# Reordering the first tile's routing, low parts and up products, and moving one context product to VectorE

## The edit

On the matmul engine the first tile's order changes: after the second tile's front transposes and the third group's high products come the first group's transposes of h, one up product, the second group's low products, two more up products, and then the third group's low products. On VectorE the second tile's context product (GpSimd's before) stands ahead of the first tile's routing, the second group's four low parts behind its scaling, and the third group's scaling behind the second tile's quotients. ScalarE's order follows; one high part moves ahead of the first tile's `norm_hi`. There are three more warming matmuls.

```diff
             def transpose_front(t):
-                if t == 1:
-                    pe.wait_ge(pv_pool_done, 1)
-                else:
-                    pe.wait_ge(pv_done, t + 1)
+                pe.wait_ge(pv_done, parts_to(t))
...
                 for c in range(NC):
-                    if g == NG - 1 and c == NC // 2:
+                    if t >= 1 and g == NG - 1 and c == NC // 2:
                         transpose_h(t, 0)
...
             add_y0(1)
-            keep_warm(6)
+            keep_warm(9)
...
             down_low(0, 0)
             down_rest(0, 1)
-            down_low(0, 1)
             transpose_front(1)
             down_high(0, 2)
             down_rest(0, 2)
+            transpose_h(0, 0)
+            up_plain(0, 0)
+            down_low(0, 1)
+            up_plain(0, 1)
+            up_plain(0, 2)
             down_low(0, 2)
             transpose_h(0, 1)
+            transpose_shares(0)
...
                 if t == 0:
-                    for i in range(PER_G):
-                        up_plain(t, i)
-                    transpose_shares(t)
-                    transpose_h(t, 2)
                     up_plain(t, 3)
                     up_plain(t, 4)
                     transpose_y(t + 1)
                     up_plain(t, 5)
+                    transpose_h(t, 2)
                     transpose_front(t + 2)
...
             down_high(2, 1)
+            down_high(1, 0)
             norm_hi(0)
-            down_high(1, 0)
             down_high(1, 1)
             exp_k(1)
             keep_x1()
             nc.scalar.preload_act_table_set(GELU_TANH)
             gelu(0, 0)
             gate_tanh(0)
-            gelu(0, 1)
             scan_copy(1, 0)
-            scale_h(0, 1)
+            scan_copy(1, 1)
             h_out(0, 0)
-            scan_copy(1, 1)
             act.wait_ge(bu_in, 16)
             act.wait_ge(bu_zero, 1)
             nc.scalar.activation(bu[0:KB, :], bu_raw[:, :], ACT.Copy).then_inc(bu_hi_done, 1)
+            gelu(0, 1)
+            scale_h(0, 1)
+            h_out(0, 1)
             gelu(0, 2)
             nc.scalar.preload_act_table_set(LN_EXP)
             reciprocals(1, 0)
-            h_out(0, 1)
             reciprocals(1, 1)
...
             down_low(0, 3)
-            for c in range(NC):
-                down_low(1, c)
+            weigh_ctx(1)
             routing(0)
             shares(0)
             scale(0, 0)
+            for c in range(NC):
+                down_low(1, c)
             carry(1)
...
             present(1, 1)
-            scale(0, 2)
             quotient(1, 0)
             quotient(1, 1)
+            scale(0, 2)
             weigh_ctx(2)
...
-            pool.wait_ge(rows_in[0], 16)
-            pool.wait_ge(p_done, parts_to(1))
-            pool.wait_ge(wd_lo_pool_done, 1)
-            Q.tensor_tensor(cv(1), cv(1), pk[:, 1, :], ALU.mult).then_inc(pv_pool_done, 1)
```

More of the change, by code:

```diff
@@ L188, in build @@
         p_done, pT_half = sem("p_done"), sem("pT_half")
-        pv_done, pv_pool_done, pT_done = sem("pv_done"), sem("pv_pool_done"), sem("pT_done")
+        pv_done, pT_done = sem("pv_done"), sem("pT_done")
         sc_done, carry_done, scan_done, nd_done = sem("sc_done"), sem("carry_done"), sem("scan_done"), sem("nd_done")
@@ L1066, in _ @@
             shift1(2)
-            pool.wait_ge(pv_pool_done, 1)
+            pool.wait_ge(wd_lo_pool_done, 1)
             pool.wait_ge(bu_hi_done, 1)
             pool.wait_ge(parts_step, 2)
-            pool.wait_ge(pv_done, 3)
+            pool.wait_ge(pv_done, parts_to(2))
             Q.tensor_tensor(bu[KB // 2:KB, :], bu_raw[KB // 2:KB, :], bu[KB // 2:KB, :].bitcast(F32),
```

## What the kernel has to compute

```python
x = x + tanh(g_xattn) * wkv(time_decay, time_first, k=layernorm(x), v=ctx)
n = layernorm(x)
probs = softmax(n @ gate_w.T); rw, sel = top_k(probs, 2); rw = rw / rw.sum()
combine = zeros(T, 8).at[rows, sel].add(rw)
down = einsum('td,ebd->teb', n, wd) + bd
h = gelu(down) * combine[:, :, None]
out = einsum('teb,edb->td', h, wu) + combine @ bu + gelu(n @ ws_d.T + bs_d) @ ws_u.T + bs_u
x = x + tanh(g_ffn) * out
```

## Where the time went without the edit

| | before |
|---|---|
| time, median of 3 | 95.51 us (95.49 to 95.75) |
| profiled execution: time / span of its slowest core | 96.18 us / 94.1 us |
| matmul engine busy | 85.6 us (91%) |
| VectorE busy | 70.8 us (75%) |
| ScalarE busy | 56.5 us (60%) |
| GpSimd busy | 17.9 us (19%) |
| share of the chain that ended last | matmul engine 60%, DMA 16%, VectorE 10%, ScalarE 7% |

### Profiler output for the unedited kernel

The page is one execution under the profiler, slowest core; times in us unless marked ns, Lnnn a source line. Parts: engine busy times, 40 slices in busy tenths (PEclk is TensorE's granted clock), DMA queues, the critical chain, the costliest instruction groups (busy, mean ns, idle before and its releaser), DMA issues.

```text
span 94.1 us, 1382 instructions; the slowest of 8 cores (92.8 to 94.1 us)
## 1 busy us (share of the span) xinstructions
PE 85.6 (91%) x435; PEld 65.4 (70%) x435; DVE 70.8 (75%) x170; ACT 56.5 (60%) x119; POOL 17.9 (19%) x44
## 2 busy tenths in 40 slices
PE   5969988699969889999999999999999999999960
PEld 5958977469957245579984574999644569997830
DVE  5455997999897989698999859869867894647230
ACT  5067989199757997663689965647996322251000
POOL 4062423766133004303200020001000100200000
PEclk9999999999999999999999999999999999999999
DMA  1999999999700491000020000001100002000003
GB/s 21 262 190 285 288 310 308 313 352 265 170 26 0 105 395 61 0 0 7 0 112 0 0 0 0 0 0 57 61 0 0 0 3 112 0 0 0 0 0 112
DMA packets 2616, 8.97 MB, mean 95 GB/s; under 512 B 343, under 2 KB 626, under 8 KB 2610
## 3 DMA queue, kind: packets, MB, share of 16 engines
q1 hardware_dynamic: 2402, 8.10, 27.4%
q0 software_dynamic: 208, 0.80, 4.2%
HBM read 7.05 MB, written 1.05 MB: 86 GB/s over the span
## 4 chain that ended last, share of the span: by engine, by line
PE 60%; DMA 16%; DVE 10%; ACT 7%; issue 2%; POOL 1%; DVEq 0%; POOLq 0%; ACTq 0%
PE up_ps L402 20%; DMA wd_lo<-wd_raw 13%; PE down_ps L356 7%; PE down_ps L342 7%; PE down_ps L335 7%; PE hT_ps L375 4%; DMA row<-rows 3%; PE front_ps L255 3%; DVE nd L763 3%; ACT nd L520 3%; DVE nd L772 2%; PE up_ps L424 2%; PE up_ps L415 2%; PE up_ps L418 2%; PE down_ps L317 2%
## 5 line engine op out<-in xcount | busy, mean ns | idle before, releaser
L402 PE MATMUL up_ps<-wu_raw,h_all 128*128 128x512 f32 x54 | 25.7, 598 | 0.2 <-ACT h_all L571 0.2
L402 PEld LDWEIGHTS up_ps<-wu_raw,h_all 128*128 128x128 f32 x54 | 9.4, 190 | 7.6 <-issue 6.2
L356 PE MATMUL down_ps<-wd_lo,n_hi 128*128 128x384 f32 (+1 forms) x48 | 11.6, 350 | 0.7 <-DMA wd_lo<-wd_raw 0.7
L558 ACT ACTIVATE act_h<-down_ps 128x384 f32<-128x384 f32 x12 | 5.9, 491 | 10.6 <-DVE lg L831 7.3
L763 DVE TENSOR_TENSOR_SCAN nd<-decay_row,nd 128x516 f32<-128x516 f32 x8 | 9.9, 1243 | 2.1 <-ACT nd L520 1.9
L335 PE MATMUL down_ps<-wd_hi,n_hi 128*128 128x384 f32 (+1 forms) x48 | 11.0, 350 | 0.1
L342 PE MATMUL down_ps<-wd_hi,n_lo 128*128 128x384 f32 (+1 forms) x48 | 10.6, 343 | 0.0
L335 PEld LDWEIGHTS down_ps<-wd_hi,n_hi 128*128 128x128 f32 x48 | 8.2, 188 | 2.4 <-issue 2.3
L356 PEld LDWEIGHTS down_ps<-wd_lo,n_hi 128*128 128x128 f32 x48 | 8.4, 188 | 1.2 <-DMA wd_lo<-wd_raw 1.1
L342 PEld LDWEIGHTS down_ps<-wd_hi,n_lo 128*128 128x128 f32 x48 | 8.3, 188 | 0.6 <-DVE n_lo L823 0.5
L520 ACT ACTIVATE nd<-front_ps,s_old 128x256 f32<-128x256 f32 x16 | 6.5, 474 | 1.3 <-PE front_ps L255 1.3
(11 more groups left out here) (118 smaller groups left out, 155.6 us busy)
## 6 DMA issues: line engine op xcount, KB each, us to landing
wu_raw<-w_up SPq DMA_DIRECT2D x3, 768.0 KB, 15.8
wd_raw<-w_down SPq DMA_DIRECT2D x2, 768.0 KB, 11.4
row<-rows SPq DMA_DIRECT2D x3, 512.0 KB, 11.1
wd_raw<-w_down SPq DMA_DIRECT2D x1, 784.0 KB, 7.4
wd_lo<-wd_raw POOLq DMA_DIRECT2D x1, 768.0 KB, 12.2
out<-row SPq DMA_DIRECT2D x3, 256.0 KB, 2.0
row<-rows SPq DMA_DIRECT2D x1, 336.0 KB, 4.2
row<-rows SPq DMA_DIRECT2D x1, 256.0 KB, 3.2
```

Of the source, the lines that this page charges most:

```text
L356: nc.tensor.matmul(acc, n_hi[:, c, :], wd_at(wd_lo, g, c), start=False, stop=False)
L402: mm = nc.tensor.matmul(up_ps[:, :], h_all[:, i, :], wu_raw[:, i, :], start=(i == 0), stop=(i == NH - 1))
L558: nc.scalar.activation(act_h[:, g, :, :].rearrange("p i b -> p (i b)"), down_ps[:, g, at:at + GROUP_H], ACT.Gelu).then_inc(gelu_done, 1)
```

## Timing with the edit

Slower: a run takes 4.8% more time than it did.

The kernel became slower: 100.06 us median (99.86 to 100.74) against 95.62 us (95.49 to 95.75) for the kernel before, a ratio of 1.048 (95% interval 1.043 to 1.053), or 4.4 us. The profiled execution took 99.86 us; its cores spanned 95.8 to 97.9 us, where the cores of before spanned 92.8 to 94.1 us.

What follows compares the result with a forecast made beforehand. The matmul engine, busy without pause from the second tile's down products (about 41.0 us), sets the end; 0.5 plus about 0.5 is 1 us later, less some 0.2 us if early steps are quicker: 96.3 us, range 95.2 to 97.0.

Steps and rivals of the forecast that it cites:

- The end moves with the moment at which the second tile's down products begin: Matmul engine, busy 49.84 of 50 us from 41 us: the end follows the start of these products, about 41.0 us.
- The summing DMA leaves the path, and VectorE's stall goes: DMA landing at 27.9 us no longer holds the scan copies; VectorE's last three low parts lose the stall in their 2.59 us.
- The table load 0.5 us later than before: ScalarE: load that began at 31.0 us begins at about 31.6; reciprocals and quotients follow 0.5 us later than before.
- ScalarE's wait for the second group's transposes and their copy: ScalarE, after gelu 0.5 and scaling 1.0: wait for the transpose and its copy 1.1 us, then the last gelu 0.5.
- the bias of the second group's products: Matmul engine: the four low parts end at 27.3 us on VectorE, their products and bias at 28.4.
- The third group's scaling costs 0.5 us behind the quotients: VectorE: 0.56 us of scaling behind the quotients, ahead of the third tile's product and the residual; about 0.5 us later.

## Looking back

### Why the prediction was wrong

The forecast was slower, 96.3 us with a range to 97.0; measured were 100.06 us, 4.4 us slower instead of 0.7 to 0.8. The direction and the place were right, the size was not.

**The main cause.** Putting routing and up products ahead made the second expert group late on VectorE, matmul engine and ScalarE, and the second tile's reciprocals stand behind that group in ScalarE's order. ScalarE's table load ahead of the reciprocals began 13.3 us after a core's first down product instead of 10.5 us before; the second tile's down products came 3.2 us later after a core's first down product (23.78 instead of 20.57 us on core 6), and the matmul engine sat idle 2.8 us in front of the transposes of the quotients. Behind that idle time most cores also lost the full clock, about 1.4 us more; together the two make up the 4.4 us, to within 0.2. With the second group's low parts, their products, gelu and scaling put back early, and the up products behind, the kernel took 95.52 us, with all else of the change kept. That shows the cause; how the loss divides between routing ahead and up products ahead is known only in part: with two of the up products alone moved back behind the second group's transposes, 0.8 of the 3.2 us came back.

**The end moves with the moment at which the second tile's down products begin.** Right. What follows them took 52.95 us after and 52.99 us before on the same core.

**The summing DMA leaves the path, and VectorE's stall goes.** It happened, but it was worth nothing. The summing DMA is the one that makes the third group's low parts. The trace that the forecast read was that of core 5, the slowest, where this DMA landed late enough to hold the second scan copy; that execution took 96.18 us, more than the three timed beside it (95.49 to 95.75). On the seven other cores the chain of before holds no part of that DMA: on five it runs through VectorE's scan of the second tile, on two through the first tile's transposes and ScalarE's table load. The stall was real too (six low parts took 4.01 us, and 2.91 us with the product moved to VectorE alone), but that run came out at 95.67 us, no different from before: with VectorE's stall gone, the DMA stood on the chain of five of eight cores. The two paths end close together, so that shortening the one left the other.

The Trainium skill, page "SBUF — State Buffer", section "SBUF: two separate sides", says that VectorE and GpSimd share a port pair as "an exclusive lock, not a bandwidth split", and that an instruction with two inputs in SBUF can be held by it. The 1.1 us that vanished agree with it.

**The table load 0.5 us later than before.** ScalarE loads a table ahead of the second tile's reciprocals, and the forecast had this load 0.5 us later (31.6 against 31.0 us; its own figures give 0.6). Here it failed most, in two terms. The first is what it set against: 31.0 us was core 5 with its late DMA, while the other seven began that load at 29.8 to 30.4 us. Counted from the first down product, so that cores can be compared, the load stood at 10.5 to 10.6 us on those seven and at 11.5 us on core 5; the forecast put it at 12.1 us (31.6 less the 19.47 us of core 5's first down product), and 13.3 us were measured. The second term is the 1.1 us that it gave to ScalarE's wait for the second group's transposes and their copy. Measured were 1.9 us, 1.41 of waiting and 0.49 of copy: two up products of 0.86 us each and the third group's low products stood ahead of these transposes on the matmul engine. Up to the bias of the second group's products the forecast was about right (its end forecast at 28.4 us, measured at 28.5 on core 6 and 29.0 on core 5). The load began at 32.36 us on core 6, against 29.97 before, 2.4 us later; as that core's first down product had come 0.4 us sooner, 2.8 of the 3.2 us are there.

**The third group's scaling costs 0.5 us behind the quotients.** The size came out, by luck; the cause was wrong. From the table load to the second tile's down products it took 10.49 us on core 6, against 10.04 before, so 0.45 us were lost there. But with the scaling alone put back ahead of the quotients, the second tile's down products still came 23.75 us after the first, and the kernel took 100.47 us. The matmul engine's own queue behind the quotients' transposes ends no sooner. The change put the third group's transposes into that queue, where they take 0.33 us. They probably account for most of the 0.45 us: with the second group early again and these transposes left in the queue it still took 10.48 us. No run moved them alone.

**The clock.** Missing from the forecast. After the matmul engine's 2.05 us wait in front of the quotients' transposes the granted clock fell on five of eight cores in the profiled execution, on the slowest to a mean of 0.64 over 4.8 us, so mostly to the lower of its two levels (1.2 instead of 2.4 GHz): an up product there took 1.91 us, where the same one took 1.02 us on a core that kept the clock. With that idle time filled by matmuls of no use the clock held in three of four executions and the kernel took 98.51 us, 1.5 us less, with nothing else changed. The Trainium skill, page "TensorE: Matmul & The Clock Gate", section "Part 1: The HAM clock gate", says that "the default state is throttled, and activity releases the throttle", between 2.4 and 1.2 GHz; the rows agree: the clock fell behind idle time, and matmuls that compute nothing of use kept it.

### What to carry to other kernels

When work is moved ahead on one engine, follow what it pushes back through every engine's fixed order: here the second group's gelu moved back from 24.89 to 28.55 us on core 6, and the next tile's reciprocals, which don't need it, stood behind it on ScalarE. Work that can fill the matmul engine's idle time is best kept for the place where it will wait; spent early, the engine idles later and may lose its clock too. And before a wait is priced from the slowest core's page, see whether the other cores have that wait at all (here, in the execution that was read, one of eight had it).

### What was not expected of the hardware

Behind waits of 2.05 and 0.75 us on the matmul engine some cores lost the full clock and others kept it, with the same program: in seven executions of the changed kernel, from three to all eight cores showed a mean clock of 0.960 to 0.983, on both dies. With 1.06 us left of the first wait, by moving two up products, none fell in one execution and two or three in three others; with the waits filled to 0.17 and 0.37 us by matmuls of no use, none in three and two in one; with 0.21 and 0.76 us, in the kernel with the low parts first again, none in ten. The waits are those of the profiled execution of each kernel; mean clocks of 0.993 and above, which the kernel before shows too, are not counted.
